# Order of a row placement and two loads in the sync queue of a 16-batch attention stage

**Profile.** One profiled execution on the slowest core, in us unless ns is written; L12 is line 12 of the kernel. 1 busy time (PEld: TensorE's weight loads), 2 busy tenths in 40 slices (PEclk: granted clock), 3 DMA queues, 4 the chain that ended last, 5 costly groups with the idle time before them and its releaser, 6 DMA issues. The chain is left out here.

```text
span 844.8 us, 19043 instructions
## 1 busy us (share of the span) xinstructions
PE 639.8 (76%) x5128; PEld 543.7 (64%) x5137; DVE 569.7 (67%) x1917; ACT 392.6 (46%) x922; POOL 305.9 (36%) x407
## 2 busy tenths in 40 slices
PE   4889878888886188988986502999999999999000
PEld 3669767677774066766765401888888888888000
DVE  1257777777675266788886359777777777776672
ACT  1335534445443255665543235555555555554132
POOL 0025343443443201366666652222222222222341
PEclk9889999999997599999996655999999999999555
DMA  5142434334331100011111123122222222221674
GB/s 184 35 142 84 101 98 96 102 87 110 78 95 26 25 1 3 2 40 53 53 53 64 52 102 126 58 75 75 75 75 75 75 75 75 75 73 50 229 245 131
DMA packets 48604, 69.17 MB, mean 82 GB/s; under 512 B 10576, under 2 KB 35280, under 8 KB 48560
## 3 DMA queue, kind: packets, MB, share of 16 engines
q1 hardware_dynamic: 40144, 46.29, 19.7%
q0 software_dynamic: 6480, 17.87, 5.7%
q10 hardware_dynamic: 1936, 4.46, 1.8%
HBM read 40.21 MB, written 24.19 MB: 76 GB/s over the span
## 5 line engine op out<-in xcount | busy, mean ns | idle before, releaser
L1569 POOL DMA_INDIRECT results<-all_w_qkv,ex_home x71 | 67.8, 955 | 203.9 <-DVE all_w_qkv L1709 198.6
L1608 ACT ACTIVATE ex_hid_hi<-ex_p_t 128x256 fp32r<-128x256 f32 x142 | 46.9, 382 | 77.9 <-PE ex_p_t L1765 77.9
L144 PE MATMUL ex_p_y<-ex_w_hi,ex_hid_hi 128*128 x284 | 81.6, 287 | 1.1 <-DVE ex_hid_lo L1701 1.1
L849 POOL DMA_INDIRECT dispatched<-all_xh,all_slot_u x64 | 68.1, 1064 | 35.6 <-issue 16.6
L145 PE MATMUL ex_p_y<-all_w,ex_hid_hi 128*128 x284 | 80.3, 283 | 0.0
L146 PE MATMUL ex_p_y<-ex_w_hi,ex_hid_lo 128*128 x284 | 79.7, 281 | 0.0
L1709 DVE TENSOR_SCALAR all_w_qkv<-ex_p_y,ex_gate 128x256 f32<-128x256 f32 x71 | 34.4, 484 | 50.8 <-PE ex_p_y L146 50.8
L144 PE MATMUL ex_p_h<-ex_w_hi,ex_x_hi 128*128 x142 | 63.1, 444 | 0.5 <-DVE ex_x_lo L1694 0.5
L144 PEld LDWEIGHTS ex_p_y<-ex_w_hi,ex_hid_hi 128*128 128x128 f32 x284 | 53.6, 189 | 13.3 <-issue 10.2
L1595 ACT ACTIVATE ex_xm_t<-ex_p_x,all_ln_b,all_ln_w 128x128 f32<-128x128 f32 x142 | 57.6, 466 | 7.5 <-PE ex_p_x L1746 7.5
L1602 ACT ACTIVATE all_w_proj<-ex_p_h 128x512 f32<-128x512 f32 x71 | 42.5, 598 | 39.0 <-PE ex_p_h L146 39.0
(11 more groups left out here) (244 smaller groups left out, 1852.4 us busy)
## 6 DMA issues: line engine op xcount, KB each, us to landing
ex_xm<-dispatched SPq DMA_DIRECT2D x71, 130.5 KB, 2.1
all_w<-in_moe_w_dram SPq DMA_DIRECT2D x32, 256.0 KB, 3.1
all_w<-results SPq DMA_DIRECT2D x12, 512.0 KB, 7.0
shared_x_t<-in_x_t_dram SPq DMA_DIRECT2D x16, 256.0 KB, 7.1
at_x_tok<-in_x_dram SPq DMA_DIRECT2D x16, 256.0 KB, 7.2
all_resid<-at_x SPq DMA_DIRECT2D x32, 128.0 KB
out_dram<-all_w ACTq DMA_DIRECT2D x6, 512.0 KB
dispatched<-all_tail SPq DMA_DIRECT2D x8, 261.0 KB
```

The source lines that it names most:

```text
L144: nc.tensor.matmul(out, a_hi, b_hi, start=(start and i == 0), stop=False)
L849: nc.gpsimd.indirect_dma_start(out=dram["dispatched"], out_offset=bass.IndirectOffsetOnAxis(ap=keep["slot_u"][g % SENDS][:, u, k:k + 1], a ...
L1569: nc.gpsimd.indirect_dma_start(out=dram["results"], out_offset=bass.IndirectOffsetOnAxis(ap=home[par][:, 0:1], axis=0), in_=ym[par], in_of ...
L1608: nc.scalar.activation(hid_hi[par][:, cs, :], p_t[half], ACT.Copy).then_inc(s["hid_high"], 1)
```

**Timings so far.**

| what | value |
|---|---|
| time, median of 3 | 838.17 us (837.17 to 844.68) |
| profiled execution: time, span | 846.86 us, 844.8 us |
| TensorE (PE) busy | 639.8 us, 76% |
| VectorE (DVE) busy | 569.7 us, 67% |
| ScalarE (ACT) busy | 392.6 us, 46% |
| GpSimd (POOL) busy | 305.9 us, 36% |
| 165 to 180 us: PE, DVE, POOL busy | 12.31, 11.25, 6.04 of 15 us |
| 165 to 180 us: granted TensorE clock, DMA share | 1.00, 0.40 |

**Task.**

```python
def attn(x, w_qkv, w_out, b_out):
    q, k, v = split(x @ w_qkv.T)
    q, k = elu(q) + 1, elu(k) + 1
    kv = einsum('bnhd,bnhm->bhdm', k, v)
    z = 1 / (einsum('bnhd,bhd->bnh', q, k.sum(axis=1)) + 1e-6)
    return einsum('bnhd,bhdm,bnh->bnhm', q, kv, z).reshape(x.shape) @ w_out.T + b_out

def xattn(x, ctx):
    scores = (x @ Wq.T + bq) @ (ctx @ Wk.T + bk).T
    return softmax(scores) @ (ctx @ Wv.T + bv)

x = layernorm(x + attn(x))
x = layernorm(x + xattn(x, ctx))
x = layernorm(x + ffn(x))      # batch-axis attention, router, top-2 of 8 experts
```

**Patch.** The load of a batch is cut in two. The placing of rows, of one batch further back (n-4 for n-3), stands between the halves and no longer behind them. The loop runs one turn longer.

```diff
-                def load(k):
+                def load_rows(k):
                     if k.off(2).there:
                         load_x_t(k.off(2))
                     wait(sp, s_ready[0], k.n - 1)
                     sp.dma_start(x_tok[k.par][:, :, :], ...)
+
+                def load_context(k):
                     wait(sp, v_mm, k.n - 1)
                     sp.dma_start(ctx_b[k.par][:, :, :], ...)
                     load_experts(k)
...
-                load(Batch(0, 0))
-                load(Batch(0, 1))
+                for n in range(2):
+                    load_rows(Batch(0, n))
+                    load_context(Batch(0, n))
                 load_later_weights()
-                for n in range(2, B + 3):
+                for n in range(2, B + 4):
                     if n < B:
-                        load(Batch(n // 2, n % 2))
-                    if n >= 3:
-                        place_rows(Batch((n - 3) // 2, (n - 3) % 2))
+                        load_rows(Batch(n // 2, n % 2))
+                    if n >= 4:
+                        place_rows(Batch((n - 4) // 2, n % 2))
+                    if n < B:
+                        load_context(Batch(n // 2, n % 2))
```

**Predicted.** It took a loop through the sync queue as the bound in the two attentions, then TensorE with VectorE. Eleven steps times 2.95 us (14.45 to 11.5) save 32 us, nothing added elsewhere: 806 us, range 799 to 817.

**Effect.** Change in run time: -4.0%.

| kernel | time, median | ratio to the kernel before, 95% interval |
|---|---|---|
| before | 840.63 us (837.17 to 844.68, 4 runs) | |
| changed | 807.58 us (802.92 to 810.23, 4 runs) | 0.9599 (0.953 to 0.9668) |

The change saves 33 us, about 4%.

A forecast was written before the change was run, and what follows sets the result against it.

The forecast's parts named there:

- the loop and its parts: Two attentions: GpSimd waits for x_tok, ScalarE for the shift, the queue for finished rows; GpSimd's waits total 89.7 us.
- that the loop had to be opened: Sync queue in the two attentions: taking the placing from ahead of x_tok opens the loop; TensorE with VectorE then sets the pace.
- the shared queue: Sync queue: x_tok no longer shares its queue with 256 KB of row placement just ahead; no separate time given.
- that the load then waits only for the sum that frees its buffer: Load of x_tok: it waits only for that sum, read about 165 us, and can be issued some 6 us earlier.
- the new step: Step of the two attentions: 11.5 us instead of 14.45, with placings beside the loads and VectorE nearly full.
- The sum for the stage: Stage of the two attentions: eleven steps times 2.95 us saved is 32 us.
- The feared outcomes: Two ways to miss: x_tok landing later, for 856 us, or a lower TensorE clock, halving the gain.
- A landing of 12 us behind the expert weights: Strongest way to a slower kernel: x_tok lands in 12 us, not 7; step grows 1.6 us, 856 us; slower by over 1%: 0.02.
- A lower clock for a busier TensorE: Milder miss: the granted clock of a busier TensorE falls, halving the gain; no chance of its own given.

**Why the prediction came out right, and where its reasons were loose.**

**The main cause.** In the kernel before, each step ran around a loop through the sync queue: GpSimd computes a shift, ScalarE finishes rows with it, the queue places them and only then issues x_t and x_tok, and GpSimd stands still until x_tok has landed. One round, from ScalarE's rows at 169.75 to the next at 184.29 us, is 14.54 us: 1.12 to the placing, 1.88 to x_tok, 7.35 until GpSimd goes on, 4.19 to the next rows.

```profile
184.29 1.09 ACT L513 ACTIVATE at_x<-at_s,at_shift,at_rstd 128x256 f32<-128x256 f32 x2 [3.86 <-POOL at_shift L454]
```

From one issue of x_tok to the next it was 14.39 to 14.70 us in each of the eight rounds from 99.94 to 216.22 us, and the pace from batch 3 to batch 14 was 14.45 us a step. With TensorE busy throughout a step takes 11.1 us; the kernel before ran at 11.06 us ahead of its first placing. The change takes the placing of finished rows from in front of x_tok, and the eleven steps ran at 11.16 us, with TensorE busy 15.00 of 15 us. That is 36.2 us less in the traces and 33 us less in the medians.

**The wait and the transfers cost most together.** With both the wait for finished rows and their transfers in front of x_tok the kernel took 839.9 us. With only the wait in front it took 804.8, with only the transfers in front 814.2, with neither 806.5 us. Taking the transfers away, with the wait kept, gave 35 us; taking the wait away, with the transfers kept, gave 26 us; both together gave 33 us. So the two gains don't add: the loop has a length, it counts only above the 11.1 us of TensorE, and the transfers put into it 1.25 us of issues and 3 to 4 us of landing. The transfers alone still cost 8 us, with steps of 12.21 us: x_tok lands late even where nobody waits for finished rows. By which wait this reaches TensorE stays open; ScalarE waited 13.6 us for the shift from 90 to 210 us, against 0.7 in the changed kernel.

**Named rightly: the loop and its parts.** The forecast read the loop from the trace, and an order that makes it longer bore it out: with the placing between the two loads, but still of batch n-3, a round grew by 1.8 us of issues to 16.34 us, and the kernel took 868.2 us. This also shows that the depth, batch n-4 for n-3, is what makes the new place work.

**Loose: that the loop had to be opened.** The forecast put the gain down to the load no longer waiting for the finished rows. With that wait put back alone the kernel took 804.8 us, no more than the changed one. The shorter landing and the 1.25 us of issues are enough to bring the round to about 9.2 us, an estimate from the rows of that kernel and the 4.19 us above. The forecast did name the shared queue, but gave it no price; it was 2.9 us of landing (7.2 to 4.3 us) in the changed kernel.

**Wrong: that the load then waits only for the sum that frees its buffer.** In the changed kernel the queue waits 92.3 us, 14 times, at the load of the context, until TensorE has read the one whose buffer it takes, and x_tok stands behind that. For the sum it waited 1.5 us in all. So the queue is still tied to TensorE, on a path that did no harm while TensorE was the pace.

**Mis-sized: the new step.** It was taken as 11.5 us, with an allowance for VectorE and for the placings beside the loads; it was 11.16 us. The sum for the stage was 32 us and the traces show 36.2. VectorE, called nearly full, is busy 12.21 of 15 us in the changed kernel and TensorE 15.00, so the allowance wasn't needed. The issue of x_tok came 6.9 us earlier in its step, for 6 foreseen. That the 32 us fell so near the 33 us of the medians is in part luck: the allowance of 0.34 us a step took 3.7 us off, while the step of the kernel before was read from an execution of 846.86 us, 8.7 above the median that the forecast started from.

**The feared outcomes did not come.** A landing of 12 us behind the expert weights, instead of 7, was to lengthen the step by 1.6 us; it was 4.3 us. That price didn't follow from the forecast's own terms: issued 6 us earlier and landing 5 us later, x_tok would still have come 1 us earlier than before. A lower clock for a busier TensorE, which was to halve the gain, didn't show either: the granted clock was 1.00 in all eight stretches of 15 us from 90 to 210 us, with the engine busy through each.

**A transfer behind another lands later.** The median landing of the same 256 KB was 4.3 us without the placing in front, 7.4 us with the placing just in front and its wait over, 7.3 us with the placing 3.66 us ahead and three more loads and x_t in between, and 3.2 us where the queue paused before x_t. In that last kernel the expert weights had more time to go ahead, which may be why; no run isolates it. The Trainium skill says in "DMA: Bandwidth & Descriptors", section "Two DMAs through the same engine are not ordered", that the descriptors in one queue of one DMA engine start in order but are pipelined. These landings agree with such a start in order; no run here separates the start of a transfer from its writes.

**What to carry to other kernels.**

An engine that waits for a load in every step, while no engine is full, is a sign of a loop: follow it from the landing to the issue, and from there to the wait that stood in front of the issue in its queue, until you are back, and add up the round. Its length counts only above the work of the busiest engine, so a part that brings it below is enough, and a second one brings little more (804.8 us with one part taken away, 806.5 with both). The part to take is worth a test: the other one alone left 814.2 us. A queue that both loads and stores in program order should have the loads that are wanted soonest in front, and a store behind them must be of work that is already done, or it holds up the loads of the next step instead.

**What the runs showed that had not been expected.**

Some operations of GpSimd and VectorE lengthen each other, and which of the two does depends on who starts first. GpSimd's root took 0.71 us in the kernel before; in the changed one the first of the two roots of a step takes 1.11 us, beside VectorE's combining of k. Both timelines, first the kernel before, then the changed one:

```profile
182.87 0.71 POOL L426 TENSOR_TENSOR at_rstd<-at_var,all_minus_half 128x2 f32<-128x2 f32 x1
```

```profile
154.96 0.69 DVE L561 SCALAR_TENSOR_TENSOR at_k<-at_e_k,at_r_k 128x512 f32<-128x512 f32 x1 [0.31 <-ACT at_v L479]
...
155.11 1.11 POOL L431 TENSOR_TENSOR at_rstd<-at_var,all_minus_half 128x2 f32<-128x2 f32 x1
```

VectorE's operation ends at 155.65, inside the longer span of GpSimd's. In the kernel before it was VectorE's combining of q that grew, beside a GpSimd operation that had started 0.10 us earlier:

```profile
171.84 1.29 POOL L440 TENSOR_TENSOR at_x_bv<-at_x,shared_b_v 128x512 f32<-128x512 f32 x1 [1.09 <-DVE at_x L629]
171.94 1.75 DVE L550 SCALAR_TENSOR_TENSOR at_q<-at_e_q,at_r_q 128x512 f32<-128x512 f32 x1 [0.26 <-ACT at_r_q L465]
```

From 90 to 210 us its median was 1.74 us there and 0.68 in the changed kernel, where VectorE starts first or at the same time and GpSimd's operation has a median of 1.67 us, against 1.29 before. The Trainium skill, "SBUF — State Buffer", section "SBUF: two separate sides", says that the two engines share a pair of ports as an exclusive lock: of a VectorE operation with two inputs in SBUF and a GpSimd operation that reads SBUF, the one that starts first holds it for the whole instruction and the other waits. The rows agree with it in both directions, though no run isolated it. No cost shows in the changed kernel, where TensorE is busy throughout.

Second, TensorE's granted clock was 0.77 from 90 to 120 us in the kernel with the placing between the loads but still of batch n-3, where the engine was busy 23.14 of 30 us, and 1.00 in the changed kernel, where it was busy 30.00 of the same 30 us. The busy time alone doesn't decide it: the same slow kernel had 1.00 from 120 to 135 us with 12.10 of 15 us busy, and the kernel before 1.00 from 105 to 120 us with 12.14.
